# Loading strip 1 of two adjacency matrices in three pieces of columns instead of whole rows

### What does this kernel compute?

```
# x: 1354 x 512, adj: 1354 x 1354, float32
S    = (adj + adj.T) * 0.5 + I
dinv = where(deg > 0, deg ** -0.5, 0),  deg = sum(S, axis=1)
y    = (adj @ (dinv[:, None] * S * dinv[None, :])) @ x
out  = layernorm(x + y, axis=-1, eps=1e-5)
```

### Which lines change?

Strip 1's rows of `adj` and of `AT` are each loaded in three transfers of 512, 512 and 330 columns, alternating between the two tensors, with a semaphore for each piece. VectorE waits for each piece by itself and takes three sums where it took two; the three are added by a reduction. GpSimd adds strip 1's diagonal after the first piece of `adj`. All of strip 1's six transfers are issued by SyncE, in the place of two.

```diff
     def chunks(d):
-        return ((0, 512), (512, SW), (SW, N)) if d == 0 else ((0, SW), (SW, N))
+        return ((0, 512), (512, SW), (SW, N)) if d < 2 else ((0, SW), (SW, N))
...
+                if d == 1:
+
+                    for c, (c0, c1) in enumerate(chunks(1)):
+                        sp.dma_start(ring_strip(1, P, c0, c1), adj[P:2 * P, c0:c1]).then_inc(ca_here[1][c], 16)
+                        sp.dma_start(AT[:, 1, c0:c1], adjt[P:2 * P, c0:c1]).then_inc(ct_here[1][c], 16)
+                    load_x(1)
+                    continue
                 load_rows(ring_strip(d, P, 0, N), adj, k, a_here[d])
                 load_rows(AT[:, k, :], adjt, k, at_here[d])
                 load_x(d)
...
-                if d == 0:
-                    pool.wait_ge(ca_here[0], 16)
+                if d < 2:
+                    pool.wait_ge(ca_here[d][0], 16)
                 else:
                     pool.wait_ge(a_here[d], 16 if k < FULL else 32)
...
                 for c, (c0, c1) in enumerate(chunks(d)):
-                    if d == 0:
-                        dve.wait_ge(ca_here[c], 16)
-                        dve.wait_ge(ct_here[c], 32 if c == 2 else 16)
+                    if d < 2:
+
+                        dve.wait_ge(ca_here[d][c], 16)
+                        dve.wait_ge(ct_here[d][c], 32 if d == 0 and c == 2 else 16)
...
-                if d == 0:
-                    nc.vector.tensor_reduce(deg[:, 0:1], sums[:, 0, :], mybir.AxisListType.X,
+                if d < 2:
+                    nc.vector.tensor_reduce(deg[:, d:d + 1], sums[:, d, :], mybir.AxisListType.X,
                                             ALU.add).then_inc(deg_done, 1)
```

More of the change, by code:

```diff
@@ L156, in gcn_residual_layernorm_kernel @@
         at_here = [sem(f"at_here{d}") for d in range(NT)]
-        ca_here = [sem(f"ca_here{c}") for c in range(3)]
-        ct_here = [sem(f"ct_here{c}") for c in range(3)]
+        ca_here = [[sem(f"ca_here{d}_{c}") for c in range(3)] for d in range(2)]
+        ct_here = [[sem(f"ct_here{d}_{c}") for c in range(3)] for d in range(2)]
         x_here = [sem(f"x_here{e}") for e in range(NX)]
@@ L286, in _ @@
             for c, (c0, c1) in enumerate(chunks(0)):
-                sp.dma_start(ring_strip(0, P, c0, c1), adj[0:P, c0:c1]).then_inc(ca_here[c], 16)
-            sp.dma_start(AT[:, 0, CUT:N], adjt[0:P, CUT:N]).then_inc(ct_here[2], 16)
+                sp.dma_start(ring_strip(0, P, c0, c1), adj[0:P, c0:c1]).then_inc(ca_here[0][c], 16)
+            sp.dma_start(AT[:, 0, CUT:N], adjt[0:P, CUT:N]).then_inc(ct_here[0][2], 16)
             load_x(0)
@@ L432, in _ @@
             for c, (c0, c1) in enumerate(((0, 512), (512, SW), (SW, CUT))):
-                act.dma_start(AT[:, 0, c0:c1], adjt[0:P, c0:c1]).then_inc(ct_here[c], 16)
+                act.dma_start(AT[:, 0, c0:c1], adjt[0:P, c0:c1]).then_inc(ct_here[0][c], 16)
             def x_high(d):
@@ L761, in _ @@
             warm_up(WARM)
-            pe.wait_ge(ct_here[0], 16)
+            pe.wait_ge(ct_here[0][0], 16)
             warm_up(WARM2)
```

### What did one profiled run look like?

One profiled execution on the slowest core, in us unless ns is written; L12 is line 12 of the kernel. 1 busy time (PEld: TensorE's weight loads), 2 busy tenths in 40 slices (PEclk: granted clock), 3 DMA queues, 4 the chain that ended last, 5 costly groups with the idle time before them and its releaser, 6 DMA issues.

```text
span 171.7 us, 2299 instructions
## 1 busy us (share of the span) xinstructions
PE 165.3 (96%) x848; PEld 144.8 (84%) x848; DVE 106.1 (62%) x213; ACT 53.2 (31%) x75; POOL 22.5 (13%) x42
## 2 busy tenths in 40 slices
PE   6999999999999999999999999999999999999990
PEld 6977888888888888999988888889999988888880
DVE  6697998978998239375146178455312347777542
ACT  2134444425442239183137122111122321110002
POOL 2212440433341000000000011010100001211101
PEclk9999999999999999999999999999999999999998
DMA  5999999999982800004002004412210001341111
GB/s 168 397 418 411 416 406 404 407 240 295 412 217 65 287 0 2 0 0 97 0 2 50 25 0 122 122 61 65 66 56 0 0 4 61 124 122 61 61 65 61
DMA packets 9131, 24.77 MB, mean 144 GB/s; under 512 B 1158, under 2 KB 1542, under 8 KB 9120
## 3 DMA queue, kind: packets, MB, share of 16 engines
q1 hardware_dynamic: 8688, 24.01, 40.7%
q10 hardware_dynamic: 432, 0.61, 1.1%
HBM read 20.32 MB, written 2.88 MB: 135 GB/s over the span
## 4 chain that ended last, share of the span: by engine, by line
PE 92%; DMA 3%; DVE 2%; SPq 1%; issue 0%; POOL 0%; ACT 0%; DVEq 0%; ACTq 0%
PE bank L736 12%; PE bank L734 12%; PE bank L735 12%; PE bank L793 10%; PE bank L802 10%; PE bank L797 10%; PE bank L747 7%; PE bank L746 7%; PE bank L745 7%; DMA AT<-in_adjt 3%; PE bank L741 2%; PE bank L740 2%; PE bank L757 2%; SPq L287 1%; PE bank L752 1%; PE bank L751 1%
## 5 line engine op out<-in xcount | busy, mean ns | idle before, releaser
L466 ACT ACTIVATE w_hi<-AT 128x640 fp32r<-128x640 f32 (+1 forms) x21 | 15.5, 743 | 42.7 <-PE bank L736 30.9
L734 PE MATMUL bank<-u_hi,w_hi 128*128 128x512 f32 (+1 forms) x65 | 25.3, 389 | 0.0
L736 PE MATMUL bank<-u_hi,w_lo 128*128 128x512 f32 (+1 forms) x65 | 25.1, 386 | 0.0
L735 PE MATMUL bank<-u_lo,w_hi 128*128 128x512 f32 (+1 forms) x65 | 25.1, 386 | 0.0
L605 DVE TENSOR_TENSOR w_lo<-AT,w_hi 128x640 fp32r<-128x640 f32 (+1 forms) x21 | 17.2, 824 | 10.2 <-ACT w_hi L466 10.1
L381 POOL TENSOR_TENSOR rstd<-mv,mhalf 128x1 f32<-128x1 f32 x11 | 6.0, 549 | 109.8 <-DVE mv L625 109.8
L793 PE MATMUL bank<-v_hi,w_hi 128*128 128x512 f32 x72 | 18.1, 393 | 0.3 <-DVE w_hi L567 0.3
L797 PE MATMUL bank<-v_lo,w_hi 128*128 128x512 f32 x72 | 17.8, 389 | 0.0
L802 PE MATMUL bank<-v_hi,w_lo 128*128 128x512 f32 x72 | 17.8, 389 | 0.0
L793 PEld LDWEIGHTS bank<-v_hi,w_hi 128*128 128x128 f32 x72 | 13.3, 188 | 3.6 <-ACT w_hi L450 0.5
L797 PEld LDWEIGHTS bank<-v_lo,w_hi 128*128 128x128 f32 x72 | 13.5, 188 | 2.8
(11 more groups left out here) (90 smaller groups left out, 290.8 us busy)
## 6 DMA issues: line engine op xcount, KB each, us to landing
AT<-in_adjt SPq DMA_DIRECT2D x9, 677.0 KB, 16.4
xs<-in_x SPq DMA_DIRECT2D x21, 256.0 KB, 4.0
ring_early<-in_adj SPq DMA_DIRECT2D x7, 677.0 KB, 16.7
out<-xs SPq DMA_DIRECT2D x11, 256.0 KB, 2.0
ring_own<-in_adj SPq DMA_DIRECT2D x2, 677.0 KB, 11.7
AT<-in_adjt ACTq DMA_DIRECT2D x2, 256.0 KB, 4.5
ring_own<-in_adj SPq DMA_DIRECT2D x2, 256.0 KB, 4.2
t_hi<-t_hi SPq DMA_DIRECT2D x2, 253.9 KB
```

The source lines that it names most:

```text
L466: nc.scalar.activation(at_part(w_hi, n), at_source(n), ACT.Copy).then_inc(h_hi_done, 1)
L734: nc.tensor.matmul(dst, hi, v_high, start=first, stop=False)
L735: nc.tensor.matmul(dst, hi, v_low, start=False, stop=False)
L736: return nc.tensor.matmul(dst, lo, v_high, start=False, stop=last)
```

### How long did it take before?

| what | value |
|---|---|
| median of three runs | 173.37 us |
| the profiled execution's own time | 173.57 us |
| its span | 171.7 us |
| TensorE matmuls busy | 165.3 us (96% of the span) |
| VectorE busy | 106.1 us (62%) |
| ScalarE busy | 53.2 us (31%) |
| share of the chain that ended last: TensorE, DMA, VectorE | 92%, 3%, 2% |
| first real matmul after the warm-up | 9.35 us |
| one sum of 512 columns of strip 0 (VectorE) | 0.69 us |
| one sum of 1024 columns of strip 1 (VectorE) | 1.23 us |

### What was expected?

TensorE, hardly stopping from 9.35 us, was taken to set the end; 173.37 + 0.35 us for strip 2's later landing gave 173.72, less what is absorbed 173.7 us, range 173.3 to 174.1.

### Did it help?

Change in run time: +0.27%.

| what | before | after |
|---|---|---|
| median | 173.51 us (173.22 to 173.94, 13 runs) | 174.01 us (173.87 to 174.21, 13 runs) |
| ratio, after to before | | 1.0027, 95% interval 1.002 to 1.0035 |
| profiled execution: time, span | 173.57, 171.7 us | 173.92, 171.8 us |
| time less span | 1.87 us | 2.12 us |
| span of all 13 runs | | 171.6 to 172.1 us |

The change costs 0.27%, some 0.47 us. Only 0.1 us of it shows in the two profiled spans; the time outside of the span grew by 0.25 us. The other executions, whose spans are on record too, give the split more closely. The changed kernel's 13 have a median span of 171.8 us and took 2.11 to 2.29 us more than their spans (median 2.21). The kernel before, in its executions beside the experiments, has a median span of 171.5 us (29 on one chip) and 171.6 us (23 on another), and 49 of these 52 took 1.83 to 1.93 us more (median 1.88).

What follows compares the result with a forecast made beforehand.

Steps and rivals of the forecast that it cites:

- Strip 2 lands later, because 256 whole-row packets become 768, and TensorE stalls one for one: Strip 2's DMA: 32 more packets per engine delay its sum and strip 1's low part; 0.6 us at most, 0.35 counted.
- a line through two queues' means: DMA packet price: SyncE's 127 ns for 3.1 KB and ScalarE's 69 ns for 1.4 KB give about 20 ns a packet.
- An earlier strip 1 gives nothing back, since VectorE is busy until 11.30 us and not waiting for data; the gap stays: Strip 1's first eight matmuls: pieces landing sooner find VectorE busy, so none of the at most 0.18 us comes back.
- its rival: Strips 0 to 2: packet size free, earlier GpSimd diagonal closes half the 0.18 us gap, 173.3 us; faster by over 0.2%: 0.04.
- Three sums cost 0.07 us on strip 1's scale: VectorE at strip 1: two sums of 512 for one of 1024, less overlap, make its scale some 0.07 us later.

### Why the time came out as forecast, and why most of the reason was another

**The main cause.** The change makes the kernel some 0.47 us slower (ratio 1.0027), and the larger part of that, some 0.3 us, lies outside of the span. The third sum of strip 1 makes VectorE's program three instructions longer (317 in the trace instead of 314), and with that one more block of 8 KB of instructions is fetched, 1.6 us after the span's last event. Three VectorE instructions that do nothing, added to the kernel before, bring this fetch and cost 0.3 us (173.76 against 173.44 us) with the span as it was; the changed kernel with three idle VectorE waits left out loses the fetch and stands at 173.67 us, where the change as made stands at 174.01. It is VectorE's program that counts, not the whole program's length: strip 1 in six pieces with VectorE's program as before has 2303 instructions and no such fetch, the three added VectorE instructions make 2302 and have it. The size follows from all executions on record. The 36 of the three kernels whose trace has the fetch took 2.11 to 2.31 us more than their spans (median 2.21); of the 92 of the five kernels whose trace has none, 86 took 1.83 to 1.93 (median of the 92: 1.88).

By the Trainium skill, Runtime: NRT & Kernel Launch, section Instruction fetch mechanics, an engine's sequencer fetches instructions in blocks of 16 KiB ahead of use, and crossing a block's end is mostly hidden. The traces agree that instructions come in blocks, though each packet of q14 has 8 KB, and if the further fetch marks such a crossing, it is not hidden behind the span: 0.3 us.

**The number: right, in part by luck.** The forecast was 173.7 us from a base of 173.37, a third of a microsecond slower; measured were 174.01 against 173.51. Its sum left out the larger term, the 0.3 us outside of the span, and counted 0.35 us for a term that was worth some 0.2 us or less, so the two errors partly offset each other.

**"Strip 2 lands later, because 256 whole-row packets become 768, and TensorE stalls one for one": the late landing and the stall are shown, the size was too large.** In the records, packets of 1320, 2048 and 5416 bytes took 58, 84 and 208 ns: by the last two some 9 ns of each is independent of its length, where the forecast drew a line through two queues' means and found 20 ns. With these, strip 1 takes 512 x 84 + 256 x 58 instead of 256 x 208 engine-ns, which is 0.29 us more on each of 16 engines. Strip 2's sum began 0.13 us later in the changed kernel's trace (15.41 against 15.28 us). Counted from strip 0's last sum, the three kernels with pieces have it 8.16 to 8.21 us later and the four with ordinary whole-row loads 7.87 to 8.15. So the term is nearer 0.15 us than the 0.35 counted. TensorE then did stall at strip 1's low part, as said: its last eight matmuls took 2.06 us instead of 1.82, after a wait of 0.34 us of the weight load for VectorE's low part. That it is the packets and not the four further transfers that make strip 2 late rests on these durations; no run separates the two.

**"An earlier strip 1 gives nothing back, since VectorE is busy until 11.30 us and not waiting for data; the gap stays": this step failed.** The gap at strip 1's first eight matmuls closed, 1.83 us instead of 2.00, because VectorE began strip 1's sum 0.24 us earlier, at 11.06 us. Two causes add up to this. About 0.13 us came from GpSimd: its diagonal moved from 9.57 us, on top of VectorE's low part of strip 0, to 8.55, ahead of it, and that low part took 1.41 us instead of 1.56. The same 1.41 stands in each trace where the diagonal did not overlap it (with pieces and two sums it came after, at 10.85 us), and 1.56 or 1.57 in those where it did. The forecast had this only as its rival, and put half of the gap into it.

The other 0.1 us was a wait for data after all. In the kernel before, this transfer brought strip 1's transposed rows:

```profile
3.91 0.45 SPq L281 DMA_DIRECT2D AT<-in_adjt  x1
```

By the semaphore records of the trace it had landed at 11.17 us, and the sum began 0.13 us later; strip 2's sum, whose wait for its data the timeline marks, also began 0.12 us after its landing (15.16 and 15.28 us). In the changed kernel strip 1's first pieces had landed by 9.04 us, and the sum began 0.08 us before the recorded end of the low part, where it began 0.03 us after that end before. The row of the kernel before has no idle mark because so short a gap gets none; the trace of the kernel before with idle waits added has the gap at 0.09 us (the low part over at 9.57 + 1.57 = 11.14, the sum at 11.23), likewise without a mark. So pieces that landed sooner did help here.

The gain did not reach the end: TensorE arrived earlier at the low part, which hangs on strip 2, and waited there. Net, strip 2's first matmuls began 0.08 us later. With the six pieces but the diagonal after the whole strip, it was the other way: the sum waited for the diagonal, the gap grew to 2.14 us, and no stall followed it. The gap differs from execution to execution too: in four traces of whole-row loads strip 1's first eight matmuls took 1.81 to 2.09 us.

**"Three sums cost 0.07 us on strip 1's scale": right in size, and of no account.** From the start of strip 1's sum to the start of `dinv`, the scale's last step, VectorE took 2.51 us before (11.30 to 13.81) and 2.58 to 2.59 us in the three traces with three sums, 0.08 us more. The earlier start outweighed it. With three sums and whole rows the median span was 171.6 us, that of the kernel before 171.5. What three sums cost is outside of the span.

**What stays open.** How much of the some 0.2 us inside the span belongs to the pieces is not settled closer than the scatter, which was 0.16 us in a run with nothing changed but unused semaphores: the pieces alone measured 1.0018 (1.0009 to 1.0026), with a gap of their own, and the change without its fetch 1.0009 (0.9995 to 1.0022). That the fetched block is VectorE's is inferred from the two edits that touch only VectorE's program. What is lost behind the span is open as well. No trace shows an instruction there, but the semaphore records go on: in the five kernels without the fetch the sixth update of one semaphore behind the span comes 0.65 us after the span's end and the last one 2.00 to 2.01 us after it; in the three with the fetch these come at 1.00 to 1.03 and 2.27 to 2.38 us. So the delay of 0.35 us stands ahead of the fetched packet, which moves 1.6 to 1.9 us after the span. The fetch and the delay both come with the longer program; that the one causes the other is not shown, and the packet's own transfer is not what this update waits for.

### What carries over to other kernels?

Set the span beside the time of the same execution before explaining a difference of tenths of a microsecond: when they part, the cause is not in the busy rows, and a few instructions on an engine with time to spare can be it. The split is steadier than the time: here, without the fetch, 86 of 92 executions lay within 0.1 us of each other in time less span. Where such a step shows, waits for what has been waited for already are the cheapest instructions to leave out. A transfer that is cut to arrive sooner helps only where its consumer was waiting, and what it delays behind it is priced at the next strip whose sum does wait. That a row has no idle mark does not say that it was not waiting: here a gap of 0.09 us had none, so set the landing beside the start.

### What was not expected of the hardware?

- Three more VectorE instructions (314 to 317 in the trace) brought one more 8 KB instruction fetch 1.6 to 1.9 us after the span, and 0.3 us of time, most of it lost between 0.65 and 1.0 us after the span, before the fetch.
- Transfers of 32 rows instead of 128, with the same packets, moved 214 GB/s where the kernel before moved 416, at the same busy share of the engines; a 5416-byte packet took 420 ns instead of 208.
- VectorE's low part of strip 0 took 1.56 us with GpSimd's addition on a 128 x 128 block at the same time and 1.41 without.
